# Attention output stage: router folded into the mixing product, hand-overs spread over more rounds

## The edit

The router's weights, scaled by the second norm's gain, are multiplied into mix ahead of the loop and set beside it: `wide` has 144 columns, 128 of mix, 8 of mix times router and 8 of the router alone. One product per tile then gives the mixture and both parts of the logits. The bias row of 144 columns is applied to two tiles at once, 288 columns. The tile's transpose for the router (`turn_d`), its scaled copy (`by_channel_d`) and its product (`logits`) are gone. The two parts are kept for all rows, and routing finishes the logits with four operations over all rows: the part of x times a ratio, plus the other part, times r2, plus a row for be2. The rounds are re-ordered: the output product now works on batch r-2, the mixture on r-5, the last normalisation on r-6, and there are six rounds behind the sixteen.

```diff
-        mix_b, ones = sb("mix_b", [1, D]), sb("ones", [1, P])
+        MW = D + 2 * NE
+        wide, side, ones = sb("wide", [D, MW]), sb("side", [1, 2, MW]), sb("ones", [1, P])
+        mT, be2 = sb("mT", [D, D]), sb("be2", [D, P])
+        mix_b, mb = sb("mix_b", [1, D]), sb("mb", [D, 1])
...
-        tpb, tpc, tpd, prb, prc = (pb(n, [P, 512]) for n in ("tpb", "tpc", "tpd", "prb", "prc"))
-        rp = pb("rp", [P, 512])
+        ss2, root2 = (ring(2, n, [P, TPS]) for n in ("ss2", "root2"))
+        tpb, tpc, prb, sp_ = (pb(n, [P, 512]) for n in ("tpb", "tpc", "prb", "sp"))
+        prc = pb("prc", [P, 2, 512])
+        prc4 = prc[:, :, 0:2 * MW].rearrange("p a (s n) -> p a s n", s=2)
...
-            for r in range(BATCH + 4):
+            for r in range(BATCH + 6):
                 if r + RP < BATCH:
                     paths(r + RP)
-                if r >= 4:
-                    b = r - 4
+                if r >= 6:
+                    b = r - 6
...
-            for r in range(BATCH + 2):
+            for r in range(BATCH + 3):
                 if r + 1 < BATCH:
                     paths(r + 1)
-                if r >= 2:
-                    normed(r - 2)
+                if r >= 3:
+                    normed(r - 3)
...
+            dve.tensor_copy(be2[:, :], cols[:, 4:5].to_broadcast([D, P]))
+            dve.tensor_scalar(wide[:, D + NE:], rw[:, :], cols[:, 3:4], None, ALU.mult)
+            first(dve.tensor_scalar(wide[:, 0:D], mix[:, :], cols[:, 1:2], None, ALU.mult))
+
+            def products():
+
+                dve.wait_ge(side_done, 1)
+                dve.tensor_copy(mT[:, :], sp_[:, 0:D])
+                dve.tensor_tensor(side[:, 0, 0:D], sp_[0:1, D:2 * D], mix_b[:, :], ALU.add).then_inc(side_ready, 1)
+                dve.wait_ge(side_done, 2)
+                dve.tensor_copy(mb[:, :], sp_[:, 2 * D:2 * D + 1])
+                dve.tensor_copy(wide[:, D:D + NE], sp_[:, 256 + NE:256 + 2 * NE])
+                dve.tensor_copy(res["be2_r"][:, :], sp_[:, 256 + 2 * NE:256 + 3 * NE]).then_inc(side_ready, 1)
+                dve.memset(side[:, 0, D + NE:], 0.0)
+                dve.wait_ge(side_done, 3)
+                dve.tensor_copy(side[:, 0, D:D + NE], sp_[0:1, 256 + 3 * NE:256 + 4 * NE]).then_inc(side_ready, 1)
+                dve.wait_ge(side_ready, 3)
+                dve.tensor_copy(side[:, 1, :], side[:, 0, :]).then_inc(wide_ready, 1)
...
+                dve.wait_ge(rx_ready, b + 1)
+                dve.tensor_tensor(res["ratio"][:, b * TPS:(b + 1) * TPS], rx[b % 3][:, :], rootn[b % 3][:, :], ALU.mult).then_inc(ratio_ready, 1)
 
             def mixed(b):
                 dve.wait_ge(prc_done, b + 1)
                 for t in range(TPS):
-                    ins = dve.scalar_tensor_tensor(res["x2"][:, b * TPS + t, :], X[:, b * TPS + t, :], rx[b % 3][:, t:t + 1], prc[:, t * D:(t + 1) * D], ALU.mult, ALU.add)
+                    ins = dve.scalar_tensor_tensor(res["x2"][:, b * TPS + t, :], X[:, b * TPS + t, :], rx[b % 3][:, t:t + 1], prc4[:, t // 2, t % 2, 0:D], ALU.mult, ALU.add)
                 ins.then_inc(x2_ready, 1)
+                dve.tensor_copy(rows(res["parts"], b).rearrange("p (a s) n -> p a s n", a=2), prc4[:, :, :, D:]).then_inc(parts_ready, 1)
 
             def normed(b):
                 dve.wait_ge(root2_ready, b + 1)
-                dve.reciprocal(r2[b % 2][:, :], root2[b % 2][:, :]).then_inc(r2_ready, 1)
+                r2 = res["r2"][:, b * TPS:(b + 1) * TPS]
+                dve.reciprocal(r2, root2[b % 2][:, :]).then_inc(r2_ready, 1)
                 dve.wait_ge(r2_ready, b + 1)
                 if b >= 2:
-                    dve.wait_ge(td_done, b - 1)
                     dve.wait_ge(stored[b % 2], 16 * (b // 2))
-                dve.tensor_tensor(c2[b % 2][:, :, :], rows(res["x2"], b), over(r2[b % 2][:, :], D), ALU.mult).then_inc(rows_d, 1)
-
-            def routed(b):
-                dve.wait_ge(rp_done, b + 1)
-                dve.tensor_copy(rows(res["router"], b), rp[:, 0:TPS * NE].rearrange("p (t e) -> p t e", e=NE)).then_inc(router_ready, 1)
-
-            for r in range(BATCH + 5):
+                dve.tensor_tensor(c2[b % 2][:, :, :], rows(res["x2"], b), over(r2, D), ALU.mult).then_inc(rows_d, 1)
+
+            for r in range(BATCH + 6):
                 if r < BATCH:
                     gathered(r)
-                if 1 <= r <= BATCH:
-                    by_channel(r - 1)
+                if 6 <= r:
+                    normed(r - 6)
                 if r < BATCH:
                     squares_by_head(r)
                 if 3 <= r < BATCH + 3:
-                    mixed(r - 3)
-                if 1 <= r <= BATCH:
-                    residual(r - 1)
+                    roots_of_x(r - 3)
                 if r < BATCH:
                     by_head(r)
+                if r == 0:
+                    products()
+                if 5 <= r < BATCH + 5:
+                    mixed(r - 5)
                 if 2 <= r < BATCH + 2:
-                    roots_of_x(r - 2)
-                if 4 <= r < BATCH + 4:
-                    normed(r - 4)
-                if 5 <= r:
-                    routed(r - 5)
-            dve.wait_ge(router_ready, BATCH)
+                    residual(r - 2)
+                if 1 <= r <= BATCH:
+                    by_channel(r - 1)
+            dve.wait_ge(parts_ready, BATCH)
+            dve.wait_ge(ratio_ready, BATCH)
...
-                act_e.activation(flat(xT[1][:, :, :]), tpc[:, :], ACT.Identity, bias=cols[:, 2:3], scale=cols[:, 1:2]).then_inc(xtc_ready, 1)
+                act_e.activation(flat(xT[1][:, :, :]), tpc[:, :], ACT.Copy).then_inc(xtc_ready, 1)
...
-            def by_channel_d(b):
-                act_e.wait_ge(td_done, b + 1)
-                if b >= 1:
-                    act_e.wait_ge(rp_done, b)
-                act_e.activation(flat(c1T[:, :, :]), tpd[:, :], ACT.Identity, bias=cols[:, 4:5], scale=cols[:, 3:4]).then_inc(xtd_ready, 1)
-
-            for r in range(BATCH + 5):
-                if 3 <= r < BATCH + 3:
-                    by_channel_c(r - 3)
+            for r in range(BATCH + 6):
+                if 6 <= r:
+                    squares_of_x2(r - 6)
                 if r < BATCH:
                     squared(r)
-                if 1 <= r <= BATCH:
-                    squares_of_output(r - 1)
+                if 3 <= r < BATCH + 3:
+                    squares_of_x(r - 3)
                 if r < BATCH:
                     root_by_head(r)
                 if 2 <= r < BATCH + 2:
-                    squares_of_x(r - 2)
+                    squares_of_output(r - 2)
                 if 4 <= r < BATCH + 4:
-                    squares_of_x2(r - 4)
-                if 5 <= r:
-                    by_channel_d(r - 5)
+                    by_channel_c(r - 4)
...
-            def turn_d(b):
-                pe.wait_ge(rows_d, b + 1)
-                if b >= 1:
-                    pe.wait_ge(xtd_ready, b)
-                turned(tpd, c2[b % 2], td_done)
...
             def mixture(b):
                 pe.wait_ge(xtc_ready, b + 1)
                 if b >= 1:
-                    pe.wait_ge(x2_ready, b)
-                for t in range(TPS):
-                    pe.matmul(prc[:, t * D:(t + 1) * D], xT[1][:, t, :], mix[:, :], start=True, stop=False)
-                    ins = pe.matmul(prc[:, t * D:(t + 1) * D], ones[:, :], mix_b[:, :], start=False, stop=True)
+                    pe.wait_ge(parts_ready, b)
+                if b == 0:
+                    pe.wait_ge(wide_ready, 1)
+                for a in range(2):
+                    for n in range(2):
+                        pe.matmul(prc4[:, a, n, :], xT[1][:, 2 * a + n, :], wide[:, :], start=(n == 0), stop=False, skip_group_check=True)
+                    ins = pe.matmul(prc[:, a, 0:2 * MW], ones[:, :], side[:, :, :], start=False, stop=True, skip_group_check=True)
                 ins.then_inc(prc_done, 1)
 
-            def logits(b):
-                pe.wait_ge(xtd_ready, b + 1)
-                if b >= 1:
-                    pe.wait_ge(router_ready, b)
-                projected(rp, c1T, rw, NE, rp_done)
-
+            def products():
+                pe.transpose(sp_[:, 0:D], wide[:, 0:D], ident[:, :])
+                pe.matmul(sp_[0:1, D:2 * D], cols[:, 2:3], mix[:, :], start=True, stop=True).then_inc(side_done, 1)
+                pe.wait_ge(side_ready, 1)
+                pe.matmul(sp_[:, 256:257], side[:, 0, 0:D], ones[:, 0:1], start=True, stop=True)
+                pe.matmul(sp_[:, 256 + NE:256 + 2 * NE], mT[:, :], wide[:, D + NE:], start=True, stop=True)
+                pe.matmul(sp_[:, 256 + 2 * NE:256 + 3 * NE], be2[:, :], rw[:, :], start=True, stop=True).then_inc(side_done, 1)
+                pe.wait_ge(side_ready, 2)
+                pe.matmul(sp_[0:1, 256 + 3 * NE:256 + 4 * NE], mb[:, :], wide[:, D + NE:], start=True, stop=True).then_inc(side_done, 1)
+
+            products()
             for r in range(BATCH + 5):
```

(39 more changed lines are left out.)

## What the kernel has to compute

```python
o = probs[..., 0:1]*local_s + probs[..., 1:2]*local_m + probs[..., 2:3]*local_l + probs[..., 3:4]*delta_out + probs[..., 4:5]*v_direct
o = _rmsnorm(o, norm_w)              # over each head's 32 channels
a = o.reshape(b, l, H * DV) @ Wo.T
...
n = layer_norm(x, g1, be1)
x = res + n + (n @ mix_w + mix_b)
n = layer_norm(x, g2, be2)
probs = jax.nn.softmax(flat @ router_w, axis=-1)     # flat is n, 8192 rows; router_w is 128 x 8
topw, topi = jax.lax.top_k(probs, TOP_K)
```

## Baseline

| what | value |
|---|---|
| median of 3 runs | 2126.68 us (2125.95 to 2127.66) |
| the profiled execution's own time | 2126.54 us |
| its span in the profile | 2124.8 us |
| PE (TensorE matmul) busy | 1133.3 us (53%) |
| DVE (VectorE) busy | 1016.3 us (48%) |
| ACT (ScalarE) busy | 694.1 us (33%) |
| POOL (GpSimd) busy | 735.5 us (35%) |
| one window inside the stage, 920 to 935 us | PE 10.95, DVE 9.37, ACT 5.49, POOL 4.11 us busy of 15 us |

### One profiled run, no edit

The page is one execution under the profiler, slowest core; times in us unless marked ns, Lnnn a source line. Parts: engine busy times, 40 slices in busy tenths (PEclk is TensorE's granted clock), DMA queues, the critical chain, the costliest instruction groups (busy, mean ns, idle before and its releaser), DMA issues. The chain is left out here.

```text
span 2124.8 us, 37751 instructions
## 1 busy us (share of the span) xinstructions
PE 1133.3 (53%) x13754; PEld 883.0 (42%) x13754; DVE 1016.3 (48%) x2468; ACT 694.1 (33%) x1788; POOL 735.5 (35%) x898
## 2 busy tenths in 40 slices
PE   5588801510047774577780000899992124315998
PEld 4466601410035553455560000899992112113676
DVE  5477748789612222555534000011110586686786
ACT  4356501420001111344440000555551112102998
POOL 4365548158100001222203776000004657541333
PEclk8677855975555555555555555999996567567999
DMA  8423297781265542211101221777772101000011
GB/s 240 147 104 114 106 176 139 148 168 30 61 131 136 128 123 80 84 60 60 35 26 34 73 73 58 215 218 225 226 223 74 31 24 39 24 17 10 16 31 35
DMA packets 332726, 209.29 MB, mean 98 GB/s; under 512 B 143010, under 2 KB 299812, under 8 KB 332452
## 3 DMA queue, kind: packets, MB, share of 16 engines
q1 hardware_dynamic: 305140, 183.78, 32.3%
q0 software_dynamic: 8192, 16.79, 2.7%
q10 hardware_dynamic: 19248, 6.79, 1.7%
HBM read 132.97 MB, written 74.32 MB: 98 GB/s over the span
## 5 line engine op out<-in xcount | busy, mean ns | idle before, releaser
L1404 DVE TENSOR_TENSOR ex_ys<-ex_yp,ex_pack 128x256 f32<-128x256 f32 x71 | 30.1, 424 | 429.5 <-PE ex_yp L1454 429.5
L1521 POOL DMA_INDIRECT gl_yk<-scratch_ys,gl_sl x128 | 128.5, 1004 | 40.6 <-issue 37.4
L1263 POOL DMA_INDIRECT scratch_xs<-rt_rows,rt_sl x128 | 123.1, 962 | 50.1 <-issue 36.0
L1454 PEld LDWEIGHTS ex_yp<-ex_pack,ex_hT 128*128 128x128 f32 x1136 | 137.8, 192 | 3.6
L1454 PE MATMUL ex_yp<-ex_pack,ex_hT 128*128 128x128 f32 x1136 | 138.1, 275 | 0.0
L1413 ACT ACTIVATE ex_xT<-ex_xp,ex_cols 128x256 f32<-128x256 f32 x71 | 40.1, 564 | 298.1 <-PE ex_xp L1437 298.1
L1642 PE MATMUL gl_main<-ident,gl_h 128*128 128x128 f32 x64 | 17.6, 434 | 223.8 <-DVE gl_h L102 223.8
L1444 PE MATMUL ex_hp<-ex_xT,ex_pack 128*128 128x256 f32 x568 | 136.1, 383 | 0.0
L1437 PE MATMUL ex_xp<-ident,ex_xin 128*128 128x128 f32 x142 | 28.9, 286 | 199.5 <-DMA ex_xin<-scratch_xs 199.2
L1421 ACT ACTIVATE ex_hT<-ex_hp,ex_pack 128x256 f32<-128x256 f32 x284 | 119.0, 470 | 24.7 <-PE ex_hp L1444 22.9
L669 PE MATMUL fi_F<-fi_toep,fi_vst 128*128 128x192 f32 x256 | 51.2, 347 | 122.7 <-DVEq L608 91.1
(11 more groups left out here) (291 smaller groups left out, 3437.7 us busy)
## 6 DMA issues: line engine op xcount, KB each, us to landing
ex_pack<-in_pack SPq DMA_DIRECT2D x71, 578.0 KB, 3.8
fi_toep<-in_fir_pad SPq DMA_DIRECT2D x32, 384.0 KB, 3.6
scratch_xs<-di_zrow SPq DMA_DIRECT2D x1, 9088.0 KB, 33.8
ex_xin<-scratch_xs SPq DMA_DIRECT2D x71, 128.0 KB, 2.5
scratch_ys<-ex_ys SPq DMA_DIRECT2D x71, 128.0 KB, 2.2
fi_vwin<-scratch_v SPq DMA_DIRECT2D x16, 512.0 KB, 10.9
scratch_v<-di_vt SPq DMA_DIRECT2D x16, 256.0 KB, 2.4
scratch_k<-di_kt SPq DMA_DIRECT2D x16, 256.0 KB, 2.5
```

The costliest lines, as they stand in the source:

```text
L1263: pool.indirect_dma_start(out=scr["xs"], out_offset=bass.IndirectOffsetOnAxis(ap=sl[u][:, k, t:t + 1], axis=0), in_=rows[u][:, t, :], in_o ...
L1404: dve.tensor_tensor(ys[i % 2][:, :, :], y_ps[i % 2][:, 0:SUB * D].rearrange("p (s d) -> p s d", s=SUB), b2_of(i).unsqueeze(1).to_broadcast ...
L1454: ins = pe.matmul(y_ps[i % 2][:, s * D:(s + 1) * D], hT[i % 2][:, f, s * P:(s + 1) * P], down_of(i, f), start=(f == 0), stop=(f == FC - 1))
L1521: pool.indirect_dma_start(out=yk[m][u][:, n, t, :], out_offset=None, in_=scr["ys"], in_offset=bass.IndirectOffsetOnAxis(ap=sl[m][u][:, n, ...
```

## A guess before measuring

It took one loop through VectorE and TensorE, 16.47 us a round, as the bound. Gains of 66 (full rounds) and 5 (filling), less 5 (drain), 3 (routing) and 2 (store), made 61 us less: 2066 us, range 2050 to 2084.

## Timing with the edit

Faster: a run takes 3.8% less time than it did.

The changed kernel takes 2044.99 us (median of 4 runs, 2040.32 to 2047.51) for 2126.31 us before: a ratio of 0.9616, 95% interval 0.9595 to 0.9636, 81 us less.

What follows compares the result with a forecast made beforehand.

Steps and rivals of the forecast that it cites:

- eleven full rounds: Rounds 5 to 15 of the stage: each was to save 6 us, 66 us in all.
- the filling: First rounds of the stage: prepared products cost about 4 us, rounds 3 and 4 are shorter, about 5 us net gain.
- a longer drain: Rounds behind the sixteen: one round more, with shorter rounds, was to lose 5 us.
- a late store: End of the stage: the last store now lies beside the end, 2 us lost.
- 3 for routing: Routing after the stage: four more chained operations of 0.69 us each, 3 us lost.
- The main cause: Full rounds: one loop through VectorE and TensorE repeats every 16.47 us; VectorE's other work moves ahead of its 6.88 us wait.
- the parts of the loop: Full round after: output 2.1, mixture 4.8, mixed rows 1.1, drain 0.2, residual 1.3, copy 0.7, hand-overs 0.3, together 10.5 us.
- the logits' transpose, scaled copy and product: Full rounds, TensorE and ScalarE: the change was to take these steps and TensorE's wait between them out of the loop.
- VectorE's squares: Full rounds: with gather and head scaling, claimed to lie now ahead of VectorE's wait, while TensorE works.
- the products that are prepared once in round 0: Filling: preparing the folded products was to cost about 4 us.
- the operations beside GpSimd: Full rounds: GpSimd's gating moves away from VectorE's gather, which took 0.68 us undisturbed and 1.55 us beside it.

## Review

### Why the prediction was wrong in its size

The forecast of 61 us less was a sum: 66 from eleven full rounds, 5 from the filling, less 5 for a longer drain, 2 for a late store and 3 for routing. The two traces give 73.9 from the full rounds, 16.3 from the filling and 2.7 from drain and store together, less 3.5 in and behind routing and 3.2 ahead of round 0, which makes 86.2 us between the spans and 81 between the medians. So the terms of filling and drain failed most, by 11 and 10 us, and that of the full rounds by 8.

**The main cause, and it was forecast.** The kernel before was bound by one loop through two in-order queues: VectorE copies a turned tile, TensorE makes the output product and the mixture, VectorE waits for the mixture, and its next copy came 8.1 us later. Of these, 2.3 us are the mixed rows and the residual, which stay in the loop; the rest (head scaling, the roots of x, the last normalisation, the gather) is other work that merely stood behind the wait. The new order puts it ahead of the wait: the round fell from 16.48 to 9.99 us at the same granted clock of 0.50, 5.7 us of it by this work and 0.8 by the shorter mixture. With the order alone, and nothing folded, the kernel took 2058.7 us for 2126.2 before: 67 of the 81 us. With the folding alone it took 2108.6 us: 18 us, although TensorE lost a third of its busy time (124 to 81 us in ten rounds). The two parts together make 85 us, near the 81 of the whole, but only in the total: folding gave 16 us in the ten full rounds without the new order and 8 with it, and 10 us in the stretch behind them without it and 18 with it.

**The full rounds: right in kind, 8 us too little.** The forecast took 6 us from each of eleven full rounds, 66 us. They gave 73.9: 69.1 in ten rounds and 4.8 in the last, which had been short before (14.75 us). I had added the parts of the loop to 10.5 us a round; the round measured 9.99 us at the same clock, 5.4 us in eleven rounds. Output and mixture took 6.84 us (6.9 forecast), the mixed rows, the drain of the logits' parts and the residual 2.42 us (2.6 forecast), the copy with its hand-over 0.73 us (1.0 forecast). Adding recorded durations counts the tail that the next operation of the same queue covers. The forecast also named the logits' transpose, scaled copy and product as taken out of the loop. They were not in it: with the folding alone a round at the clock of 0.50 fell only from 16.48 to 15.85 us, no more than the shorter mixture gives. And VectorE's squares, which it counts among what the new order puts ahead of the wait, stood there already.

**The clock: not in the sum.** TensorE's granted clock stood at 0.50 (its level of 1.2 GHz) in all full rounds before, with TensorE busy 75% of the time. After, with 84%, it was higher in four of the ten rounds (stretches of the changed kernel):

```profile
910.83:920.83 10.00, 8.70 (x28) 6.23 (x28) 7.57 (x23) 5.87 (x33) 3.79 (x3) 0.50 0.34 107
940.81:949.44 8.63, 6.10 (x28) 4.68 (x28) 7.48 (x23) 6.82 (x37) 3.79 (x3) 0.82 0.38 122
```

The round of 8.63 us is one in which VectorE did not wait for the mixture at all. Ten rounds of 9.99 us would be 99.9 us; it was 95.8, so the rounds with a higher clock gave about 4 us, for which the forecast had no term. The Trainium skill, "TensorE: Matmul & The Clock Gate", section "What's actually happening", says that this clock has only the two levels of 1.2 and 2.4 GHz and follows how busy the engine has been. The trace agrees on the two levels so far as a mean between them can come from a change of level inside the stretch: in the round of 8.63 us the bias products took 0.75 us, in the rounds at 0.50 1.32 us. On the second point no busy share of a round told the level here: with the order alone TensorE was busy for all of a round of 11.66 us and stayed at 0.50.

**The filling: the step that missed most.** I had put the first five rounds at about 5 us of net gain, with the products that are prepared once in round 0 inside it; they gave 16.3 us. The prepared products did cost 3.0 us of VectorE's time in round 0 (852.89 to 855.92), near the 4 forecast. But rounds 3 and 4, in which the kernel before already had its mixture and took 13.7 and 15.4 us, take 7.5 and 7.8 us, since the mixture begins only in round 5: 13.8 us of the gain. Rounds 1 and 2 are shorter too, by 2.8 and 1.6 us; that this comes from the output product's wait, which has moved a round back, is argued and not shown. All of the gain is the order's: with the order alone the filling took 35.1 us, with the folding alone 54.8, for 53.3 before and 37.0 with both.

**The drain: wrong in sign.** I had said that one more round costs 5 us and the late store 2. The stretch from the start of round 16 to routing, which holds both, became 2.7 us shorter (45.6 to 42.8). That more rounds behind the sixteen cost time is right: with the order alone the stretch from the last gather to routing grew from 60.3 to 70.8 us. What I had left out is that in the drain nothing else fills the queues, so the logits' transpose, scaled copy and product, which cost nothing in a full round, lay on the path there: 11.47 us a round with them, 6.83 without. Of the difference these steps are 3.7 us, and the shorter mixture is 0.8. With both parts of the change the stretch from the last gather took 52.8 us: 18 us less than with the order alone, which keeps the logits' steps and has two more rounds behind the sixteen. This, beside 8 us in ten full rounds, is what the folding adds to the order; it gives back 2 us in the filling and 3 in routing.

**What held.** Routing's four operations took 0.69 us each and pushed its end by 3 us, as forecast. From VectorE's last operation of the stage to its first of routing it is 6.8 us for 5.0 before, near the 2 us forecast for the late store. And the operations beside GpSimd were a real part of the loop: with only the two reciprocals of x's roots moved ahead of the wait in the kernel before, so that GpSimd's normalisation started 5 us earlier against the mixed rows, VectorE's three operations fell from 4.66 to 2.06 us, the round from 16.48 to 13.75 us and the kernel to 2104.3 us. The Trainium skill, "SBUF — State Buffer", section "SBUF: two separate sides", says that VectorE and GpSimd share a pair of ports, which an operation of VectorE with two inputs from SBUF needs; this trace agrees: the gather, with two such inputs, went from 0.68 to 1.45 us, while the mixed rows, with one input from PSUM, kept 1.12 us beside GpSimd.

**The loop in reverse.** Putting VectorE's last normalisation (0.8 us) back behind the wait in the changed kernel, with no engine's work changed, made the low-clock round 0.82 us longer (9.99 to 10.81 us); the whole kernel was 5 us slower by the medians, with intervals that overlap.

Not settled: how the 4.7 us by which the changed kernel's profiled execution lies under its median are spread. Only the clock of the profiled one can be read by stretch; the whole-run mean was 0.695 in it and 0.687 to 0.691 in the other three.

### What to carry to other kernels

Where no engine is full, look for the loop: find the one wait that comes back each round, follow it through the queues to itself, and move every call that does not belong to the loop ahead of that wait, in the queue that waits. One call that wakes another engine is worth moving even if it is short itself (0.3 us for the two reciprocals), as it sets when that engine runs and what it runs beside. Price the filling and the drain from rows of their own: work that is hidden in a full round can be on the path in the drain (here 3.7 of 11.47 us a round).

### What the runs showed of the hardware beyond what was expected

The granted clock differs between kernels with the same TensorE work. With the logits' product of its own it was 0.50 over the ten full rounds of the kernel before (TensorE busy 124 of 165 us) and 0.60 with the order alone changed (98 of 104 us). With the folded product it was 0.57 with the folding alone (81 of 149 us), 0.57 with both changes (80 of 96 us) and 0.66 with both and the last normalisation put behind the mixed rows (75 of 104 us). With the folding alone it came back in a pattern of three rounds, 15.85, 14.4 and 14.1 us long, and about 10 of the 16 us by which its ten rounds fell came with it. A busy share does not tell which level is granted: in one round TensorE was busy for all of 11.66 us at 0.50, in another for 6.1 of 8.63 us at 0.82. What sets it is open.
